# One partial-sum array instead of two: chained scatter-adds in a mixture-of-experts stage, and the adds that go with them

### What does this kernel compute?

```python
x = _layernorm(x + attention(x))                  # merge_heads
# _L0_ffn_ref: shared expert plus the two best of eight experts
shared = _gelu(xt @ W1) @ W2                      # route0, beside the choice of experts
moe = sum over the 2 chosen experts of share * (_gelu(xt @ Wu[e]) @ Wd[e])   # experts_gelu
x = _layernorm(x + shared + moe)                  # the sum is read by mix_tokens
# _L1_attn_ref: a normalisation, three products, a scan over time, a product
```

### What does the change do?

`part` shrinks to one array of 4096 rows. The attention's `x` is no longer stored there. Instead `route0` loads it from `rows[0]`, GpSimd adds the shared expert's output to it, and the sum is stored to `part`. Both choices' rows are scattered into the same array, and each scatter waits until the one before has landed. `mix_tokens` loads one array and adds nothing. Two small VectorE steps at the end of `route0`, which sent second choices to the other half, go.

```diff
-def merge_heads(nc, hs, ctx_d, sums_d, ident, out_d, also_d, xT):
+def merge_heads(nc, hs, ctx_d, sums_d, ident, out_d, xT):
...
-        norm = Norm(nc, m, x, added, out_d, ident, xT, also=(also_d,))
+        norm = Norm(nc, m, x, added, out_d, ident, xT)
...
@@ route @@
+            product = m.sb("product", [P, GT, D])
+            logit_row = [product[:, 2 * r:2 * r + 2, :].rearrange("p j d -> p (j d)") for r in range(2)]
...
-            logit_row = [whole[:, r, :] for r in range(2)]
...
@@ route, sync @@
+                for s in range(2):
+
+                    sp.wait_ge(w_low, s + 1)
+                    sp.dma_start(y[s][:, :, :], scratch_rows(shared[2], s)).then_inc(x_in[s], 16)
                 prefetch(sp)
 
-                for g in range(NGRP):
-                    sp.wait_ge(y_copied, GT * (g + 1))
-                    sp.dma_start(scratch_rows(shared[2], g), y[g % 2][:, :, :]).then_inc(part_out[g % 2], 16)
+                def step(g, s):
+                    if exists(g):
+                        sp.wait_ge(summed, GT * (g + 1))
+                        sp.dma_start(scratch_rows(shared[3], g), y[s][:, :, :]).then_inc(part_out[s], 16)
+                    if exists(g + 2):
+
+                        sp.wait_ge(part_out[s], 16 * (g // 2 + 1))
+                        sp.sem_inc(passed, 1)
+                        sp.dma_start(y[s][:, :, :], scratch_rows(shared[2], g + 2)).then_inc(x_in[s], 16)
+
+                skewed(0, 0, step)
...
@@ route, scalar, take @@
-                    if j == 0:
-
-                        act.wait_ge(*((part_out[s], 16 * (g // 2)) if g > 1 else (w_low, 2)))
-                    nc.scalar.copy(y[s][:, j, :], y_ps[j % 2][:, :]).then_inc(y_copied, 1)
+                    if beyond(g, 0):
+
+                        act.wait_ge(summed, GT * (g - 1) + j + 1)
+                    nc.scalar.copy(product[:, j, :], y_ps[j % 2][:, :]).then_inc(y_copied, 1)
...
@@ route, gpsimd @@
+            def add(g, s):
+                pool.wait_ge(x_in[s], 16 * (g // 2 + 1))
+                for j in range(GT):
+                    pool.wait_ge(y_copied, GT * g + j + 1)
+                    nc.gpsimd.tensor_tensor(y[s][:, j, :], product[:, j, :], y[s][:, j, :], ALU.add).then_inc(summed, 1)
+
...
                 if exists(g):
                     low_h(g, s)
+                if exists(g - 1):
+                    add(g - 1, 1 - s)
...
@@ route, vector, the end @@
+            settle(nc.vector.tensor_scalar(table[:, 0, :], chosen[:, :], float(T), None, ALU.add))
             settle(nc.vector.tensor_scalar(table[:, 1, :], chosen[:, :], float(T), float(T - 1), ALU.add, ALU.min))
-            if capacity is None:
-
-                settle(nc.vector.tensor_scalar(from_first[:, :], table_ps[:, 0, :], 0.0, float(-T), ALU.is_lt, ALU.mult))
-                settle(nc.vector.tensor_tensor(chosen[:, :], chosen[:, :], from_first[:, :], ALU.add))
-            settle(nc.vector.tensor_scalar(table[:, 0, :], chosen[:, :], float(2 * T if capacity is None else T), None, ALU.add))
...
@@ experts_gelu, gpsimd @@
                 pool.wait_ge(y_ready, n + 1)
+                if n > 0:
+                    pool.wait_ge(y_out, 16 * n)
                 nc.gpsimd.indirect_dma_start(out=sum_d, out_offset=bass.IndirectOffsetOnAxis(ap=table[:, 0, n:n + 1], axis=0),
-                                             in_=y[n % YS][:, :], in_offset=None, bounds_check=2 * T - 1, oob_is_err=False,
-                                             compute_op=ALU.add).then_inc(y_out[n % YS], 16)
-            for i in range(YS):
-                pool.wait_ge(y_out[i], 16 * (NT // YS))
+                                             in_=y[n % YS][:, :], in_offset=None, bounds_check=T - 1, oob_is_err=False,
+                                             compute_op=ALU.add).then_inc(y_out, 16)
+            pool.wait_ge(y_out, 16 * NT)
...
@@ experts_gelu, vector @@
                 if n >= YS:
-                    dve.wait_ge(y_out[n % YS], 16 * (n // YS))
+                    dve.wait_ge(y_out, 16 * (n - YS + 1))
...
@@ mix_tokens @@
-                for a, half in enumerate((base, second)):
-                    sp.dma_start(half[g % BS][:, :, :], scratch_rows(part_d[a * T:(a + 1) * T, :], g)).then_inc(base_in[g % BS], 16)
+                sp.dma_start(base[g % BS][:, :, :], scratch_rows(part_d, g)).then_inc(base_in[g % BS], 16)
...
-            pool.wait_ge(joined, GT * BY_DVE)
-            whole(pool, nc.gpsimd, BY_DVE)
             for g in range(NGRP):
-                if BY_DVE < g + 3 < NGRP:
-                    whole(pool, nc.gpsimd, g + 3)
...
-                if g < BY_DVE:
-                    whole(dve, nc.vector, g)
-                dve.wait_ge(joined, GT * (g + 1))
+                dve.wait_ge(base_in[g % BS], 16 * (g // BS + 1))
```

More of the change, by code:

```diff
@@ L1030, in route @@
         counts, tokens = m.sb("counts", [P, P]), m.sb("tokens", [P, TT])
-        chosen, from_first = m.sb("chosen", [P, NT]), m.sb("from_first", [P, NT])
+        chosen = m.sb("chosen", [P, NT])
         ones = m.sb("ones", [P, P])
@@ L1060, in route @@
             w2 = y[1][:, :, :].rearrange("p j d -> p (j d)").rearrange("p (k d) -> p k d", k=KF)
-        w_in, h_done, h_ready, y_done, y_copied = (m.sem(a) for a in ("w_in", "h_done", "h_ready", "y_done", "y_copied"))
+        w_in, h_done, h_ready, y_done, y_copied, summed = (m.sem(a) for a in (
+            "w_in", "h_done", "h_ready", "y_done", "y_copied", "summed"))
         w_high, w_low, x_high, x_low, h_whole, h_high = (m.sem(a) for a in (
             "w_high", "w_low", "x_high", "x_low", "h_whole", "h_high"))
-        part_out = [m.sem(f"part_out{i}") for i in range(2)]
+        x_in, part_out = ([m.sem(f"{a}{i}") for i in range(2)] for a in ("x_in", "part_out"))
         wg_in, row_done, row_copied, turned, logits_in = (m.sem("wg_in"), m.sem("row_done"), m.sem("row_copied"),
@@ L1072, in route @@
         NW = 16 * (1 + NQ * (bg is not None))
+        passed = m.sem("passed")
         block = ctx.enter_context(nc.Block())
@@ L1271, in _ @@
                                             ALU.subtract).then_inc(w_low, 1)
-                skewed(-1, 0, step)
+                skewed(-1, 1, step)
         @block.vector
@@ L1460, in experts_gelu @@
         x_in = [m.sem(f"x_in{i}") for i in range(XS)]
-        y_out = [m.sem(f"y_out{i}") for i in range(YS)]
+        y_out = m.sem("y_out")
         block = ctx.enter_context(nc.Block())
@@ L1900, in mix_tokens @@
 def mix_tokens(nc, part_d, ident, WkT, WvT, WrT, WoT, decay, first_share, scale, x, share, xT2):
-    BS, BY_DVE = 3, 2
+    BS = 3
     with ExitStack() as ctx:
@@ L1909, in mix_tokens @@
         td, tf, e1, ew, eu = (m.sb(a, [P, KD]) for a in ("td", "tf", "e1", "ew", "eu"))
-        base, second = ([m.sb(f"{a}{i}", [P, GT, D]) for i in range(BS)] for a in ("base", "second"))
+        base = [m.sb(f"base{i}", [P, GT, D]) for i in range(BS)]
         part = m.sb("part", [P, TT, 6])
@@ L1933, in mix_tokens @@
         squared, meant, turned2, copied2 = (m.sem(a) for a in ("squared", "meant", "turned2", "copied2"))
-        base_in, joined = [m.sem(f"base_in{i}") for i in range(BS)], m.sem("joined")
+        base_in = [m.sem(f"base_in{i}") for i in range(BS)]
         NW = 16 * (5 + 2 * KD)
@@ L1964, in _ @@
                 load(g)
-        def whole(eng, of, g):
-            eng.wait_ge(base_in[g % BS], 32 * (g // BS + 1))
-            for j in range(GT):
-                of.tensor_tensor(base[g % BS][:, j, :], base[g % BS][:, j, :], second[g % BS][:, j, :], ALU.add).then_inc(joined, 1)
         @block.gpsimd
         def _(pool):
-            pool.wait_ge(joined, GT * BY_DVE)
-            whole(pool, nc.gpsimd, BY_DVE)
             for g in range(NGRP):
-                if BY_DVE < g + 3 < NGRP:
-                    whole(pool, nc.gpsimd, g + 3)
                 for j, t in enumerate(tokens(g)):
@@ L2473, in network @@
     rows = [scratch(f"rows{i}", T, D) for i in range(2)]
-    part = scratch("part", 2 * T, D)
+    part = scratch("part", T, D)
     summed = scratch("summed", T, D)
@@ L2510, in network @@
                 xT = Mem(nc, turned, "turned0").sb("xT", [P, KD, T])
-                merge_heads(nc, hidden, context, prob_sums, ident, rows[0], part[T:2 * T, :], xT)
+                merge_heads(nc, hidden, context, prob_sums, ident, rows[0], xT)
                 route(nc, "route0", xT, gate0, None, ident, upto, None, table0, share0, tile_expert, prefetch0,
-                      (shared1, shared2, part[0:T, :]))
+                      (shared1, shared2, rows[0], part))
             experts_gelu(nc, rows[0], raw, wu, wd, w_in, ident, table0, tile_expert, share0, part)
```

### Where does the old version spend its time?

How to read it: one execution, slowest core, us unless ns; L and a number is a source line. 1 busy time by engine, 2 the same in 40 slices (tenths; PEclk the granted TensorE clock), 3 DMA queues, 4 the chain that set the end, 5 groups by cost and what they waited for, 6 DMA issues and landing times. The chain is left out here.

```text
span 1993.0 us, 34683 instructions
## 1 busy us (share of the span) xinstructions
PE 1702.8 (85%) x12738; PEld 1374.2 (69%) x12738; DVE 1202.6 (60%) x2634; ACT 879.8 (44%) x1734; POOL 631.8 (32%) x636
## 2 busy tenths in 40 slices
PE   5749999999999359789999949959996399999991
PEld 4624766666666238767888825549995399999991
DVE  4657677767771466746555548756674655556543
ACT  3300566667668035344333336644442044444433
POOL 1340022201112336547777613223330113323111
PEclk9965799999999559999999979989998599999996
DMA  5795133333310573013444331010114213433214
GB/s 188 259 168 70 33 73 76 87 80 70 78 40 14 175 273 129 26 57 65 72 72 72 55 130 64 1 45 22 43 43 153 58 20 95 130 95 93 78 14 170
DMA packets 141796, 173.77 MB, mean 87 GB/s; under 512 B 72298, under 2 KB 108608, under 8 KB 141632
## 3 DMA queue, kind: packets, MB, share of 16 engines
q1 hardware_dynamic: 102400, 116.06, 19.3%
q0 software_dynamic: 32128, 51.82, 12.4%
q10 hardware_dynamic: 7104, 3.67, 1.2%
HBM read 109.20 MB, written 65.54 MB: 88 GB/s over the span
## 5 line engine op out<-in xcount | busy, mean ns | idle before, releaser
L583 DVE TENSOR_REDUCE att_neg_max<-att_m_ps 128x1 f32<-128x320 f32 x496 | 234.6, 486 | 131.0 <-PE att_m_ps L410 123.2
L410 PE MATMUL att_m_ps<-att_k,att_q 96*128 96x384 f32 x496 | 229.9, 475 | 28.2 <-DMA att_k<-qk 21.0
L1754 PE MATMUL silu_h_ps<-silu_xT,silu_w_part 128*128 128x320 f32 x1536 | 237.2, 313 | 1.2 <-DVE silu_xT L1850 0.9
L1754 PEld LDWEIGHTS silu_h_ps<-silu_xT,silu_w_part 128*128 128x128 f32 x1536 | 227.5, 189 | 2.4 <-DVE silu_xT L1850 1.3
L410 PEld LDWEIGHTS att_m_ps<-att_k,att_q 96*128 96x128 f32 x496 | 103.9, 209 | 137.1 <-DVE att_neg_max L583 87.2
L1719 POOL DMA_INDIRECT summed<-silu_y,all_table x40 | 63.8, 1594 | 256.6 <-DVE silu_y L1890 149.9
L548 ACT ACTIVATE att_prob_f<-att_b_ps 128x1024 f32<-128x1024 f32 x64 | 65.5, 1023 | 172.3 <-PE att_b_ps L434 172.3
L1480 POOL DMA_INDIRECT part<-gelu_y,all_table x72 | 118.6, 1648 | 60.1 <-DVE gelu_y L1601 48.9
L1766 PE MATMUL silu_y_ps<-silu_w_part,silu_h_part 128*128 128x256 f32 x960 | 116.5, 283 | 2.2 <-DVE silu_w_part L1866 2.2
L1766 PEld LDWEIGHTS silu_y_ps<-silu_w_part,silu_h_part 128*128 128x128 f32 x960 | 115.9, 192 | 2.5 <-DVE silu_w_part L1866 2.5
L1509 PE MATMUL gelu_h_ps<-gelu_wu_part,gelu_xT 128*128 x402 | 110.1, 409 | 2.7 <-DVE gelu_wu_part L1608 2.5
(11 more groups left out here) (315 smaller groups left out, 3961.0 us busy)
## 6 DMA issues: line engine op xcount, KB each, us to landing
experts_w<-in_dram SPq DMA_DIRECT2D x24, 1024.0 KB
qk<-qkv_part POOLq DMA_DIRECT2D x32, 512.0 KB, 3.4
att_k<-qk SPq DMA_DIRECT2D x192, 64.0 KB, 2.3
att_q<-qk SPq DMA_DIRECT2D x168, 64.0 KB, 3.1
v<-qkv_v POOLq DMA_DIRECT2D x8, 544.0 KB, 4.9
att_v<-v SPq DMA_DIRECT2D x8, 544.0 KB, 4.3
qkv_x<-in_dram SPq DMA_DIRECT2D x8, 512.0 KB, 5.9
merge_c<-context SPq DMA_DIRECT2D x8, 512.0 KB, 5.2
```

What stands on the lines that cost most here:

```text
L410: nc.tensor.matmul(bank[:, 0:2 * LOCAL].rearrange("p (a n) -> p a n", a=2), q[b][0:MROW, x, :], local_and_global(b, x), start=True, stop=T ...
L583: ins = nc.vector.tensor_reduce(neg_max[p % 2][:, x:x + 1], m_ps[u % 2][:, 0:LOCAL + 2 * BLK], AX.X, ALU.max, negate=True)
L1754: mm = nc.tensor.matmul(h_ps[u % 2][a][:, :], w12_part[f % RING][wp][:, a, k, :], xT[s][xp][:, k, rows], start=(i == 0), stop=(i == 3 * KD ...
```

### How fast was the old version?

| | us |
|---|---|
| median of three runs (1994.81 to 1997.29) | 1995.54 |
| the profiled execution | 1994.81 |
| its span in the profile | 1993.0 |
| merge_heads, about | 661 to 732 |
| route0, about | 732 to 870 |
| experts_gelu, about | 870 to 1155 |
| mix_tokens, about | 1156 to 1309 |
| silu scatters, from first to last | 1637 to 1957 |

### What was predicted before the run?

TensorE was taken to set the expert stage's pace, transfers and VectorE to share merge's limit, and engines to take turns in mix. +68 +6 -4 -8 = +62 on 1994.8 gave 2057 us, range 2030 to 2092.

### Faster or slower?

Slower: a run takes 3.2% more time than it did.

| | before | changed |
|---|---|---|
| median, us | 1995.67 (1994.81 to 1997.29) | 2060.71 (2058.89 to 2065.66) |
| ratio, 95% interval | | 1.0319 (1.0294 to 1.0344) |
| span of the profiled execution, us | 1993.0 | 2056.7 |
| mean granted TensorE clock | 0.901 | 0.899 |

A forecast was written before the change was run, and what follows sets the result against it.

The forecast's parts named there:

- Part 1: Expert stage (experts_gelu): each scatter waits for the one before, 4.64 us per tile against 3.61, +68 us.
- Uses up the buffers within some four tiles: Expert stage: scatters slower than 3.61 us exhaust the four `y` buffers within some four tiles, then set the stage's pace.
- They can slip by a few tiles unseen: Expert stage: gathers run six tiles ahead, so being late by a few tiles would cost nothing.
- the 119 us for 5.4: Expert stage, upper bound: the gather delays the landing by 0.75 us, 5.4 us per tile, stage +119 us.
- the 18 for 4.9: Expert stage: a pace of 4.9 us per tile adds 18 us, giving the forecast's own upper end, 2078.
- The sign that I named for being wrong: Expert stage: forecast wrong if scatter L1480 is still released by VectorE in mid-stage, or its idle is far from 3 us.
- rival 4: Expert stage: TensorE's short idle gaps lower its clock to 1.2 GHz, over +220 us, 2200 or more; chance 2%.
- rival 1: Expert stage: scatters land under 3.61 us, hiding the new wait; only the other parts count, -6, 1989 us; chance 7%.
- Part 2: route0: GpSimd's 32 new adds slow VectorE's burst preparation and delay the last store, +6 us, bounds +1 to +14.
- the one of the bursts: route0: VectorE's burst preparation, slower beside GpSimd's adds, costs 1.3 us in each of four groups.
- Part 3: merge_heads: one of two 512 KB stores per group goes, half of VectorE's idle is won, -4 us, bounds 0 and -8.
- Part 4: mix_tokens: second load and all adds go, 3.5 us at the head and 4.8 in steady groups, -8, bounds -5 and -11.

The follow-up runs named there:

- the one without gathers: The chain alone with gathers for the first four tiles only, the later 68 tiles reusing those tokens: 2063.55 us, one execution.
- eight-buffer kernel: The changed kernel with eight `y` buffers in experts_gelu instead of four: 2065.72 us, one execution.
- chain with plain writes: The chain alone with scatters that overwrite instead of adding: 1996.79 us, one execution.
- all but the chain: The changed kernel with unchained scatters into a `part` of two halves, mix_tokens reading only the first: 1990.25 us, ratio 0.9968 to the kernel before.
- the chain alone: The kernel before with one edit, each experts_gelu scatter waiting for the landing of the one ahead: 2070.58 us, ratio 1.0365.

### Why was the prediction right?

**Part 1, the mechanism: right. Its mean pace: a little low.** The chain sets the pace and was priced from the second layer's chained scatters: 4.64 us predicted, a median of 4.66 measured, and 3.53 for the empty ones as predicted. The mean over tiles 5 to 67 is 299.89 / 63 = 4.76 us, because some intervals are long. In some GpSimd starts late, as from 1132.08 to 1138.12 above: there VectorE saw the landing at 1136.06, on time, and GpSimd started 2.06 us later with "issue" as its only reason. In others the landing is late: that of the scatter at 965.24 was seen at 971.05, 5.81 us after its start. I don't know either cause. A delay between tiles 52 and 53 is in every kernel but the one without gathers. Before, it made an interval of 4.91 us, and the next ones were 3.18 until it was made up. A chain has no such slack, so each delay stays. That is +7.6 us on the 292.3 of the prediction. The first five took 25.43 us instead of 28.6, since from the second on their issue fell to 1.57 us: at 882.89 the scatter (2.82 us) starts within one of the steps in which VectorE makes low parts of the weights (881.92, 2.28 us), and so does the one of 3.44 us at 912.94 (912.62); at 889.62 and 894.28 (1.58 and 1.57) the scatter starts just ahead of one (890.27 and 894.37). Together +72.2 instead of +68.

**"Uses up the buffers within some four tiles": wrong, harmless.** VectorE first waits for a landing at tile 17. The slack is four tiles of 3.61 less 3.91 for the landing and about 1.2 from L1601 to its scatter, 9.3 us. The lag grows by 1.05 per tile, so it takes nine tiles or more.

**"They can slip by a few tiles unseen", of the gathers: wrong, harmless too.** A gather stands behind the chained scatters in GpSimd's order, so it slips as far as they do. TensorE is then held in two ways, by VectorE, which is late with the steps behind its L1621, and by the late gather (34.1 us, 44 times, in the list of waits). Each alone holds it at nearly the same pace: with eight buffers it is the gather (4.67 us), and without gathers VectorE (4.61 us).

**The prices of the bounds.** The sum has 63 tiles at the chain's pace. The 119 us for 5.4, the 18 for 4.9 and the 2092 took 68, which makes them 1 to 4 us too large. Nothing hangs on it.

**The sign that I named for being wrong was badly chosen.** "L1480 still released by VectorE in mid-stage" is what the trace prints in 54 tiles, with the forecast true. The eight-buffer kernel shows that this is a matter of who signals last. The idle time that it prints before a scatter is no better a sign, 1.75 where I had said 3.07, because the gather takes up the rest of the gap. The distance between scatters was the sound sign.

**TensorE's share.** I said near 80%, though 268 us of work in a stage of 353 are 76%. It is 291 of 360.55 us, 81%, over the stage, and 87% in the 100 us in the middle. There 520 matmuls have 86.72 us, 167 ns each, against 665 in the same 100 us of the kernel before, 150 ns each: part of the gaps is booked as work, since the ends of matmuls are modelled.

**The clock and the other rivals.** The mean clock of the stage is 0.95, where the earlier trace rows has 0.98. Most of that costs nothing: it is 0.51 from 1210.00 to the end of the stage, where TensorE has no matmul left. But twice in the second half it fell for some 3 us, the first time soon after the late scatter of 1138.12, when TensorE had idled 1.97 us for a gather (at 1143.92):

```profile
1145.50:1148.50 3.00, 3.00 (x15) 2.90 (x14) 0.48 (x1) 0.49 (x1) 1.13 (x2) 0.50 0.30 66
```

The second is 1183.00 to 1186.00 at 0.51. So the short, regular gaps left the clock at 1.00, and rival 4 did not happen, but it is not wholly unchanged. The chain with plain writes is rival 1 made real: its scatters are 3.30 us apart, under 3.61, and the stage is as long as before. With the landing 2.04 us or less behind the issue I had put the kernel at 1989, and all but the chain measured 1990.25. In the changed kernel it was 3.09, restart included.

**Part 2, route0: size +3.7 instead of +6, and only in part by the way I named.** My terms add up to 6.5, which I wrote as 6. Counted from the stage's start, the first of the four products behind bursts (L1164, L1149 before) begins 0.25 us later than before, the three intervals between the four are longer by 0.50, 1.19 and 1.04, and the last store is issued 0.8 later behind the last product, the price that I had set on the last add. Together that is 3.7. So the term that I sized wrong is the one of the bursts: 1.3 us for each of four groups, where there are three intervals that grew by 2.7 us in all.

I expected the growth from VectorE's L1409 taking 3.04 instead of 1.95. Its successor L1432 takes 2.49 there and L1424 0.91. In this execution most of it came from TensorE (timeline, the windows' columns as above):

```profile
816.84 1.18 PE L1140 MATMUL route_table_ps<-route_in_tile,route_in_slot 128*128 128x216 f32 x8 [1.84 <-DVE route_in_tile L1432]
817.82 7.42 PE L1164 MATMUL route_y_ps<-route_w_part,route_h_part 128*128 128x256 f32 x48
```

```profile
818.00:820.50 2.50, 2.50 (x14) 2.50 (x13) 2.44 (x2) 1.22 (x2) 2.32 (x2) 0.50 0.00 0
```

After 1.84 us of idling, a granted clock of 0.50, the 1.2 GHz level, stood for part of the next 48 matmuls, which took 7.42 us. Before, after the 1.70 and 1.73 us of the earlier trace rows, the same 48 took 5.92 and 5.93, and the corresponding window had:

```profile
824.00:826.50 2.50, 2.50 (x23) 2.50 (x23) 2.38 (x2) 1.59 (x3) 2.33 (x3) 1.00 0.00 0
```

23 matmuls instead of 14 in 2.5 us. It is tempting to blame the 0.14 us more of idling. The other executions refute that: the chain alone, which has the route0 of before, fell after 1.70 us, and all but the chain, which has nearly that of the changed kernel, did not fall after 1.84:

```profile
823.33 1.15 PE L1125 MATMUL route_table_ps<-route_in_tile,route_in_slot 128*128 128x216 f32 x8 [1.70 <-DVE route_in_tile L1409]
824.31 7.41 PE L1149 MATMUL route_y_ps<-route_w_part,route_h_part 128*128 128x256 f32 x48
```

```profile
822.20 1.15 PE L1140 MATMUL route_table_ps<-route_in_tile,route_in_slot 128*128 128x216 f32 x8 [1.84 <-DVE route_in_tile L1432]
823.18 5.93 PE L1164 MATMUL route_y_ps<-route_w_part,route_h_part 128*128 128x256 f32 x48
```

In the chain alone the slower product made its interval 1.03 us longer, which is what the two slow ones cost here (1.19 and 1.04). But in all but the chain the later products took 5.93, 6.17 and 5.93 us, and route0 was still 142.27 us long. There VectorE's L1432 took 4.15, 3.05 and 3.04 us in a row, where L1409 had taken 3.04, 1.95 and 1.95: what I had predicted. How the 2.7 us are shared between VectorE beside GpSimd's adds and TensorE's clock differs from one execution to the next, and no run separates them.

**Part 3, merge: -7.2 instead of -4.** I halved VectorE's idle time of 7.9 us. In the window 674.90 to 714.80 VectorE is busy 35.53 of 39.90, 89% where it was 84% in the earlier trace rows. Nearly the whole bound was there to win, in this execution; where merge has the code of the changed kernel it took 64.40, 66.33 and 66.80 us, against 70.72 and more before:

```profile
674.94 0.72 POOL L897 TENSOR_TENSOR merge_x<-merge_scaled,merge_hidden 128x256 f32<-128x256 f32 x1 [2.72 <-DVE merge_scaled L873]
...
681.53 1.42 POOL L897 TENSOR_TENSOR merge_x<-merge_scaled,merge_hidden 128x256 f32<-128x256 f32 x2 [3.78 <-DVE merge_scaled L873]
...
694.66 1.41 POOL L897 TENSOR_TENSOR merge_x<-merge_scaled,merge_hidden 128x256 f32<-128x256 f32 x2 [3.77 <-DVE merge_scaled L873]
```

The groups are 6.57 us apart (two in 13.13). Before, some were: 676.28, 682.86, 690.92, 697.85. The late ones, such as 690.92, are gone. TensorE's wait for loads fell from the 39.0 us of the earlier trace rows to 33.1, which was too weak a measure of it.

**Part 4, mix: -6.7 instead of -8.** The lines at the head and the shorter L2171 are there (2.09 and 2.10 us), but the period is 15.66 us in the steady part, not 15.16:

```profile
1267.02 2.09 DVE L2171 TENSOR_SCALAR layer_x<-mix_base,mix_mean_var,mix_inv 128x256 f32<-128x256 f32 x4
...
1281.97 2.10 DVE L2171 TENSOR_SCALAR layer_x<-mix_base,mix_mean_var,mix_inv 128x256 f32<-128x256 f32 x4
...
1297.59 1.77 DVE L2171 TENSOR_SCALAR layer_x<-mix_base,mix_mean_var,mix_inv 128x256 f32<-128x256 f32 x3
...
1313.25 2.10 DVE L2171 TENSOR_SCALAR layer_x<-mix_base,mix_mean_var,mix_inv 128x256 f32<-128x256 f32 x4
```

The 15.16 in the earlier trace rows was one short interval of a row, as 14.95 is here (1267.02 to 1281.97). One interval is not a period: 15.62 and 15.66 follow. Counted from the stage's start, the first of these lines comes 3.5 us earlier, as predicted. The next six intervals save 3.8 us together, and the last, which was the 15.16, is 15.66 and gives 0.5 back.

### What carries over to other kernels?

A wait from each transfer to the next turns throughput into latency: price it as issue, landing and restart (here 1.57 + 2.34 + 0.75 us), and compare the sum with the pace of the bounding engine. A second accumulator, or two in flight where rows can't meet, hides it. Look for an existing chain of the same transfer in the same trace first. Where a second array costs a store and a load, move the store to a copy and let the transfer add: here that was worth 9.7 us, and one array for all cost 65.

### What did the runs show of the hardware that I had not expected?

- An accumulating indirect scatter of 128 rows of 1 KB needs 1.57 us of issue and 4.66 us from start to start in a chain. Overwriting needs 1.02 and 3.31.
- GpSimd started its next scatter 0.75 us after VectorE was seen working on the same landing.
- TensorE's granted clock at the head of a burst was 0.50 or 1.00 after the same idle time: 0.50 after 1.84 us in the changed kernel and after 1.70 in the chain alone, 1.00 after 1.70 in the kernel before and after 1.84 in all but the chain. The same 48 matmuls took 7.41 and 7.42 us at the one and 5.92 and 5.93 at the other. What decides it is open.
- With a 512 KB copy within the device's memory issued just ahead of it, a 512 KB store took 5.6 us from issue to landing (median), against 2.6 without. At the end of a stage that cost 2.9 us.
- Scatters whose rows all lie beyond the bound still stood 3.53 us apart in the chain, 1.55 of them issue.
